# Forward stage of a fused spectral and spline network on 8 cores: input in four transfers a pair, weight pieces by columns

## The chip, the cores and the metric

The kernel runs on 8 cores of one Trainium2 chip, every core with the same program and data of its own in memory. The time is that of the slowest core, in device microseconds. All cores read the whole input and all of layer 0's weights; each produces 8 of the 64 output images.

## The reference, cut to what matters

```python
x = x + L0(gn(x))   # rfftn over (64, 64, 64) padded to 127 each, 16 modes kept at each corner,
                    # per mode a 32 x 32 complex product with w1..w4, irfftn, cut to 64^3
x = x + L1(gn(x))   # cubic spline bases of each value, a weight per channel and base
x = x + L2(gn(x))   # 3 x 3 convolution of sign(x) with sums of sign(W), plus bias
x = x + L3(gn(x))   # rfft2, 32 x 32 modes, a 32 x 32 product per mode, irfft2
```

`x` is (64, 64, 64, 32) float32, 33.5 MB; `gn` normalises each depth image in 16 groups of 2 channels. Layer 0 mixes all images, so each core transforms all 64 of them.

## The kernel before

Three phases follow one another. `phase_forward` (lines 239 to 537) transforms all 64 images over height and width, two images (a "pair") at a time, 32 pairs, and gathers their group statistics. `phase_depth` (from line 540) transforms over depth, multiplies with the weights (64 "halves" of 2 MB, 128 rows of 16 KB) and transforms back over depth. `phase_images` does the rest for the core's own 8 images.

A pair is a tile of 128 partitions (64 heights times 2 images) by 2048 floats (64 widths times 32 channels), 1 MB. Six such buffers `X` lie in places that later hold weights: the names `L_once<-in_x` and `L_w<-in_x` in the trace are both input loads. SP issues them (`load`, line 283). Each buffer has a semaphore of its own in `x_in`; POOL (line 373), ACT (line 337) and DVE (line 388) wait for it, POOL and ACT to copy the pair into channel order in one of two buffers `XN`, DVE for the statistics (`bn_stats`, line 391). PE multiplies from `XN` over height (`over_h`, line 470), ACT keeps the rows (line 317), PE goes over width (`over_w`, line 481), and DVE adds the results into the modes (line 401). The load of pair s + 6 is issued once POOL, ACT and DVE have used pair s (`used`, lines 286 to 288).

Behind the loads of every second pair SP issues one piece of a half's weights (`load_piece`, line 225, at the steps in `PIECE_AT`), 12 in all: the first three halves in quarters. A quarter is every fourth row of the half, 32 rows of 16 KB. Behind the last pair come four more halves in quarters, 16 pieces, as buffers come free. The semaphore of a half counts 16 for each piece, and PE in the depth stage waits for all four. The rest of the weights is loaded in the depth stage, a half at a time (line 222), when PE has used an earlier one.

At the start SP issues, in this order: pair 0, a table, pair 1, a table, pair 2, three tables, pairs 3 to 5, four tables; then the loop over the pairs.

Of the kernel before, what the change touches and what calls it, by code (L numbers as in the profile page):

```python
# [38 lines left out]
ROW = W * C  # L39
# [144 lines left out]
class Layer0:  # L184
# [37 lines left out]
        eng.dma_start(self.weights_of(half)[:, :], self.weights[half]).then_inc(self.w_in[self.place(half)[0]], 16)  # L222

    def load_piece(self, eng, half, piece):
        eng.dma_start(self.weights_of(half)[piece::self.PIECES], self.weights[half][piece::self.PIECES]
                      ).then_inc(self.w_in[self.place(half)[0]], 16)

    def loaded(self, half):
# [4 lines left out]
def phase_forward(nc, x, consts, l0):  # L233
# [5 lines left out]
    with ExitStack() as ctx:  # L239
        pl = Places(nc, ctx, "A")  # L240
        BUFS = 6

        early, last, (once, ordered) = l0.w_buf[l0.EARLY], l0.w_buf[l0.EARLY + 1], l0.once
        X = [tile[:, half * ROW:(half + 1) * ROW] for tile in (once, early, last) for half in range(2)]
# [11 lines left out]
        x_in = [pl.sem(f"x_in{p}") for p in range(BUFS)]  # L256
# [3 lines left out]
        xv = x.rearrange("(n d) h w c -> n h d (w c)", d=PAIR)  # L260
# [3 lines left out]
        MEAN_AT = {st.BATCH * q + 9: q for q in range(3)}  # L264
        VAR_AT = {st.BATCH * q + 11: q for q in range(3)}
        OURS = 14
        FULL = 8 * KHP * PAIR
        CHUNKS = 2 * M
        RING = [*P_h, *P_z[0], *P_z[1]]
# [3 lines left out]
        def put_back(eng, e, copy, c):  # L273

            j, quad = divmod(c, 2)
            eng.wait_ge(s_t, 2 * j + 2)
            copy(by_depth[:, j].rearrange("p a c g k r -> p (a c) g (k r)")[:, :, 4 * quad:4 * quad + 4],
                 RING[c % len(RING)][:, :].rearrange("p (g n q) -> p n g q", g=4, n=4)).then_inc(s_back[e], 1)

        @block.sync  # L280
        def _(sp):
            def load(s):
                sp.dma_start(X[s % BUFS], xv[s]).then_inc(x_in[s % BUFS], 16)

            def used(n):
                sp.wait_ge(s_order, len(BANKS) * (n + 1))
                sp.wait_ge(s_order_act, n + 1)
                sp.wait_ge(st.s_bn, n + 1)

            load(0)  # L290
            sp.dma_start(fh[:], consts["fh0"]).then_inc(s_const, 16)
            load(1)
            sp.dma_start(fw[:], consts["fw0"]).then_inc(s_const, 16)
            load(2)
            for dst, name in ((st.avg, "avg0"), (st.mine, "mine0"), (ident, "ident")):
                sp.dma_start(dst[:], consts[name]).then_inc(s_stat_in, 16)
            for s in range(3, BUFS):
                load(s)
            for dst, name in ((l0.fd, "fd0"), (l0.ed, "ed0"), (l0.diag, "diag8"), (l0.box, "box0")):
                sp.dma_start(dst[:], consts[name]).then_inc(l0.tables_in, 16)  # L300
            for s in range(NP - BUFS):
                used(s)
                load(s + BUFS)
                if s in PIECE_AT:
                    l0.load_piece(sp, *PIECE_AT[s])
            for half, n in ((l0.EARLY, NP - 5), (l0.EARLY + 1, NP - 3), (l0.RING, NP - 1), (l0.RING + 1, None)):
                if n is not None:
                    used(n)
                else:
                    sp.wait_ge(s_h, len(BANKS) * NP)  # L310
                for piece in range(l0.PIECES):
                    l0.load_piece(sp, half, piece)

        @block.scalar
        def _(act):
            def copy(dst, src):
                return act.activation(dst, src, ACT.Copy)  # L317

            def keep_rows(n, b):

                lo, hi = BANKS[b]
                act.wait_ge(s_h, len(BANKS) * n + b + 1)
                if b == 0 and n >= 2:
                    act.wait_ge(s_w, n - 1)
                copy(rows[n % 2][:, lo:hi].rearrange("p g r f -> p (g r f)"),
                     P_h[b][:, 0:(hi - lo) * 2 * PAIR * KHP]).then_inc(s_rows, 1)

            def keep_turned(n):

                act.wait_ge(s_w, n + 1)  # L330
                if n >= 2:
                    act.wait_ge(s_z, 2 * (n - 1))
                copy(turn[n % 2][:, :], P_z[n % 2][1][:, 0:FULL]).then_inc(s_turn, 1)

            def order_last(n):

                act.wait_ge(x_in[n % BUFS], 16 * (n // BUFS + 1))
                if n >= 2:
                    act.wait_ge(s_h, len(BANKS) * (n - 1))
                copy(XN[n % 2][:, 2 * OURS:].rearrange("p c w -> p w c"),  # L340
                     X[n % BUFS].rearrange("p (w c) -> p w c", c=C)[:, :, 2 * OURS:]).then_inc(s_order_act, 1)

            def square_deviations(q):

                act.wait_ge(st.s_dev, q + 1)
                if q >= 1:
                    act.wait_ge(st.s_pvar, q)
                act.activation(st.dev2[:], st.dev[:], ACT.Square, scale=math.sqrt(2 * W)).then_inc(st.s_dev2, 1)

            order_last(0)  # L350
            for s in range(NP + 1):
                if s < NP:
                    keep_rows(s, 0)
                if s >= 1:
                    keep_turned(s - 1)
                if s + 1 < NP:
                    order_last(s + 1)
                if s - 1 in MEAN_AT:
                    square_deviations(MEAN_AT[s - 1])
                if s == NP:  # L360
                    square_deviations(3)
                if s < NP:
                    keep_rows(s, 1)
                    keep_rows(s, 2)
            for c in range(0, CHUNKS, 2):
                put_back(act, "act", copy, c)

        @block.gpsimd
        def _(pool):
            pool.memset(warm[:], 1.0).then_inc(s_warm, 1)  # L370
            pool.memset(st.mhalf[:], -0.5).then_inc(st.s_mh, 1)
            for n in range(NP):
                pool.wait_ge(x_in[n % BUFS], 16 * (n // BUFS + 1))
                by_channel = X[n % BUFS].rearrange("p (w c) -> p c w", c=C)
                for b, (lo, hi) in enumerate(BANKS):
                    if n >= 2:
                        pool.wait_ge(s_h, len(BANKS) * (n - 2) + b + 1)
                    hi = min(hi, OURS)
                    pool.tensor_copy(XN[n % 2][:, 2 * lo:2 * hi], by_channel[:, 2 * lo:2 * hi]).then_inc(s_order, 1)  # L379
            pool.wait_ge(st.s_mh, 1)  # L380
            pool.wait_ge(st.s_ve, 1)
            pool.tensor_tensor(l0.rstd[:], st.ve[:], st.mhalf[:], ALU.pow).then_inc(st.s_root, 1)

        @block.vector
        def _(dve):
            def statistics(s):

                dve.wait_ge(x_in[s % BUFS], 16 * (s // BUFS + 1))
                by_group = X[s % BUFS].rearrange("p (w a b c) -> p w a c b", a=G // 2, b=2, c=2)
                for pair in range(G // 2):  # L390
                    ins = dve.bn_stats(st.bn[:, s, pair, :], by_group[:, :, pair])  # L391
                ins.then_inc(st.s_bn, 1)

            def spectra(n):
# [3 lines left out]
                for sign, op in ((0, ALU.add), (1, ALU.subtract)):  # L398
                    straight, turned = [t[:, 0:FULL].rearrange("p (g h d) -> p g h d", g=8, d=PAIR)[:, :, sign:sign + M]
                                        for t in (P_z[n % 2][0], turn[n % 2])]  # L400
# [52 lines left out]
        def _(pe):  # L453
# [20 lines left out]
            def over_w(n):  # L474
# [4 lines left out]
                for ri in range(2):  # L479
                    for half in range(2):  # L480
                        ins = pe.matmul(P_z[n % 2][ri][half * 64:half * 64 + 64, 0:FULL], fw[:, ri],  # L481
                                        rows[n % 2][:, half * 8:half * 8 + 8, ri], start=True, stop=True,
# [1518 lines left out]
def build(nc, args, consts, out):  # L2001

    def scratch(name, shape):
        return nc.dram_tensor(name, shape, F32).ap()

    images = scratch("images", [4, OWN, 2, KH // 4, KW * C])
    spectra3 = scratch("spectra3", [PARTS, M3, G, 2, 2, PART_PAIRS * PAIR * M3])
    mixed = scratch("mixed", [PARTS, M3, 4, 2, PART_PAIRS * PAIR, M3 // 4 * C])
    params = (args["L1_conv_grid"], args["L1_conv_W"], args["L2_conv_W"], args["L2_conv_b"])
    with ExitStack() as kept:  # L2010
        with ExitStack() as ctx:
            with ExitStack() as once:
                l0 = Layer0(nc, ctx, once, args["L0_conv_w"])
                phase_forward(nc, args["x"], consts, l0)
            keep = LayerConstants(nc, kept, ctx, consts, params)
            phase_depth(nc, l0, keep, images)
        phase_images(nc, args["x_own"], keep, args["L3_conv_W"], images, spectra3, mixed, out)
# [57 lines left out]
```

## Time and profile before

| | us |
|---|---|
| median of 3 runs | 856.94 |
| lowest, highest | 855.61, 857.45 |
| the profiled execution | 859.96 |
| its span, first to last instruction of the slowest core (core 6) | 858.2 |
| spans of the eight cores | 845.8 to 858.2 |

| engine | busy us | share of the span |
|---|---|---|
| PE | 636.4 | 74% |
| PE weight load | 420.1 | 49% |
| DVE | 539.4 | 63% |
| ACT | 280.5 | 33% |
| POOL | 279.5 | 33% |

DMA moved 211.31 MB in 47000 packets, 246 GB/s over the span. The shares are means over phases that have different limits, so the rows below are taken by stretches. A packet in the trace is what one of the 16 DMA engines moves at a time, here a row of the transfer; the completions of a transfer are packets of 4 bytes too.

### The profile page before, as it was taken

How to read it: one execution, taken by the hardware profiler on the slowest of the kernel's cores; microseconds unless marked ns; L12 is line 12 of the kernel's file. 1: busy time of each engine (PE TensorE's matmuls, PEld its weight loads, DVE VectorE, ACT ScalarE, POOL GpSimd, SP SyncE). 2: the span in 40 equal slices, each digit the busy share in tenths (PEclk: the TensorE clock that was granted, in tenths of full speed). 3: DMA queues.
4: the chain of work that ended last, by engine and by line, in shares of the span. 5: the costliest groups of instructions: out<-in, count | busy, mean ns of one | idle time of the engine just before them, and what ended most of it. 6: DMA issues, size and time to landing. Idle time of an engine off the chain costs nothing. (4 is left out here: it accounts for less than half of the span.)

```text
span 858.2 us, 20966 instructions; the slowest of 8 cores (845.8 to 858.2 us)
## 1 busy us (share of the span) xinstructions
PE 636.4 (74%) x8935; PEld 420.1 (49%) x8935; DVE 539.4 (63%) x1084; ACT 280.5 (33%) x467; POOL 279.5 (33%) x300
## 2 busy tenths in 40 slices
PE   8878788779556676657766655647899989999667
PEld 4666676746424343334434323335245443457566
DVE  2987777888725466566655486415888788744214
ACT  3555454421301110111111011003768666743111
POOL 5898884596999000000000000005322224110000
PEclk9999998879956776786677778757899999999788
DMA  8999998349999999999999999445493335543543
GB/s 262 324 338 338 334 310 299 98 171 324 299 326 340 337 339 340 347 339 331 342 341 344 336 337 338 173 126 169 113 228 101 104 79 144 153 126 91 110 148 150
DMA packets 47000, 211.31 MB, mean 246 GB/s; under 512 B 16488, under 2 KB 27080, under 8 KB 33468
## 3 DMA queue, kind: packets, MB, share of 16 engines
q1 hardware_dynamic: 39462, 199.83, 71.6%
q0 software_dynamic: 2528, 6.25, 2.7%
q10 hardware_dynamic: 4918, 3.89, 1.6%
q8 instruction: 71, 1.16, 0.5%
q14 instruction: 21, 0.17, 0.1%
HBM read 183.22 MB, written 9.44 MB: 225 GB/s over the span
## 5 line engine op out<-in xcount | busy, mean ns | idle before, releaser
L780 PE MATMUL B_pm<-L_w,B_sz 128*32 128x256 f32 x1984 | 169.3, 501 | 123.7 <-DMA L_w<-in_L_conv_w 120.6
L780 PEld LDWEIGHTS B_pm<-L_w,B_sz 128*32 128x32 f32 x1984 | 75.3, 136 | 199.9 <-issue 95.5
L699 DVE TENSOR_TENSOR B_cross<-B_pm,L_diag 128x1024 f32<-128x1024 f32 x63 | 77.2, 1225 | 127.0 <-PE B_pm L780 125.4
L666 ACT ACTIVATE B_sz<-B_pd 32x256 f32<-32x256 f32 x128 | 47.8, 374 | 223.0 <-PE B_pd L754 220.3
L582 POOL DMA_DIRECT2D K_im<-B_y x2 | 1.4, 683 | 281.1 <-ACT B_y L666 281.1
L470 PE MATMUL A_ph<-A_fh,L_once 128*64 128x68 f32 x2048 | 75.2, 230 | 20.7 <-issue 13.3
L470 PEld LDWEIGHTS A_ph<-A_fh,L_once 128*64 128x64 f32 x2048 | 72.7, 142 | 28.6 <-issue 15.2
L704 DVE TENSOR_REDUCE B_r<-B_cross 128x128 f32<-128x1024 f32 x63 | 76.9, 1220 | 2.2
L379 POOL COPY L_once<-L_w 128x768 f32<-128x768 f32 (+2 forms) x60 | 71.6, 1240 | 9.9 <-DMA L_w<-in_x 5.7
L1383 ACT ACTIVATE C_square<-C_wk,K_shut 128x2048 f32<-128x2048 f32 x32 | 63.2, 1995 | 7.5 <-DVE C_wk L1532 6.2
L754 PEld LDWEIGHTS B_pd<-L_fd,L_modes 64*128 64x128 f32 x512 | 57.5, 308 | 16.1 <-issue 16.1
L754 PE MATMUL B_pd<-L_fd,L_modes 64*128 64x128 f32 x512 | 60.6, 399 | 5.4 <-DVE L_modes L599 5.4
L1768 PE MATMUL C_pu<-C_square,K_cb 128*32 128x512 f32 x384 | 53.3, 626 | 12.2 <-DVE C_ub L1545 11.4
L734 DVE COPY B_sz<-B_pd 32x256 f32<-32x256 f32 x120 | 50.8, 423 | 17.7 <-PE B_pd L754 14.4
L317 ACT ACTIVATE A_rows<-A_ph 128x340 f32<-128x340 f32 (+1 forms) x96 | 44.6, 482 | 37.9 <-PE A_ph L470 37.3
L391 DVE BATCH_NORM_STATS2 A_bn<-L_w 128x6 f32<-128x256 f32 x160 | 54.0, 410 | 0.0
L1775 PE MATMUL C_pf<-C_square,K_ca 128*32 128x512 f32 x384 | 52.7, 617 | 0.0
L379 POOL COPY L_once<-L_once 128x768 f32<-128x768 f32 (+2 forms) x36 | 42.9, 1245 | 12.7 <-DMA L_once<-in_x 12.0
L666 ACT ACTIVATE B_y<-B_py 128x128 f32<-128x128 f32 x32 | 8.9, 277 | 114.2 <-PE B_py L794 113.9
L481 PE MATMUL A_pz<-A_rows,A_fw 128*64 128x272 f32 x256 | 40.8, 434 | 4.9 <-issue 3.8
L596 POOL TENSOR_TENSOR L_modes<-L_modes,B_part 128x256 f32<-128x256 f32 x60 | 43.3, 743 | 2.4
L1532 DVE TENSOR_SCALAR C_wk<-C_copies,K_low,K_high 128x2048 f32<-128x2048 f32 x32 | 43.9, 1401 | 0.0
(196 smaller groups left out, 968.1 us busy)
## 6 DMA issues: line engine op xcount, KB each, us to landing
L_w<-in_L_conv_w SPq DMA_DIRECT2D x56, 2048.0 KB, 27.5
L_w<-in_x SPq DMA_DIRECT2D x20, 1024.0 KB, 16.7
L_once<-in_x SPq DMA_DIRECT2D x12, 1024.0 KB, 14.4
L_w<-in_L_conv_w SPq DMA_DIRECT2D x20, 512.0 KB, 15.1
C_copies<-C_xt SPq DMA_DIRECT2D x40, 128.0 KB, 4.1
L_once<-in_L_conv_w SPq DMA_DIRECT2D x8, 512.0 KB, 9.5
C_four<-in_x_own SPq DMA_DIRECT2D x4, 1024.0 KB, 10.2
C_copies<-in_L_conv_W SPq DMA_DIRECT2D x2, 2048.0 KB, 9.2
```

Source lines behind the costliest of these rows:

```text
L379: pool.tensor_copy(XN[n % 2][:, 2 * lo:2 * hi], by_channel[:, 2 * lo:2 * hi]).then_inc(s_order, 1)
L391: ins = dve.bn_stats(st.bn[:, s, pair, :], by_group[:, :, pair])
L470: ins = pe.matmul(P_h[b][c2 * 64:c2 * 64 + 64, (g - lo) * width:(g - lo + 1) * width], XN[n % 2][:, 2 * g + c2], fh[:, :], start=True, sto ...
L666: return act.activation(dst, src, ACT.Copy)
L699: dve.tensor_tensor(cross[:], P_m[half][:, :].rearrange("p (n b) -> p n b", b=8), l0.diag[:].unsqueeze(1).broadcast_to([128, 128, 8]), ALU ...
L704: dve.tensor_reduce(R[t % 2][:, 2 * half:2 * half + 2].rearrange("p k s o -> p (k s o)"), cross[:], AX_X, ALU.add).then_inc(s_r, 1)
L734: operands(dve, lambda d, s: dve.tensor_copy(d, s), 1, t // 2 + 1)
L754: ins = pe.matmul(P_d[:, kg * 128:kg * 128 + 128], by_depth[rows, 4 * quad:4 * quad + 4, :, :, :, kw, ri] .rearrange("p j a c g -> p (j a ...
L780: ins = pe.matmul(P_m[half][kg * 32:kg * 32 + 32, at:at + 256], SZ[kw % 2][:, 2 * half + k2, hh * 4 + kg, 2 * s:2 * s + 2] .rearrange("p r ...
L1383: act.activation(QK[n % 4], WK[n % 3], ACT.Square, bias=shut[:, n % KG:n % KG + 1]).then_inc(s_q, 1)
L1768: ins = pe.matmul(PU[w4 * C:w4 * C + C, :], CB[:, g], QK[n % 4][:, w4 * 512:w4 * 512 + 512], start=(g == 0), stop=(g == KG - 1), tile_posi ...
L1775: ins = pe.matmul(PF[w4 * C:w4 * C + C, :], CA[:, g], QK[n % 4][:, w4 * 512:w4 * 512 + 512], start=(g == 0), stop=(g == KG - 1), tile_posi ...
```

## The change

Each pair's load is issued as four transfers of 512 floats a row, into the same buffer and counted on the same semaphore; the three engines that wait for a pair wait for 64 in place of 16 a turn. A piece of weights is now a quarter of the columns of a half (128 rows of 4 KB) and no longer every fourth row. Four pieces still make a half.

```diff
     def load_piece(self, eng, half, piece):
-        eng.dma_start(self.weights_of(half)[piece::self.PIECES], self.weights[half][piece::self.PIECES]
+        columns = slice(piece * 4096 // self.PIECES, (piece + 1) * 4096 // self.PIECES)
+        eng.dma_start(self.weights_of(half)[:, columns], self.weights[half][:, columns]
                       ).then_inc(self.w_in[self.place(half)[0]], 16)
...
+        RUN = 512
+        LOAD = 16 * ROW // RUN
...
             def load(s):
-                sp.dma_start(X[s % BUFS], xv[s]).then_inc(x_in[s % BUFS], 16)
+                for at in range(0, ROW, RUN):
+                    sp.dma_start(X[s % BUFS][:, at:at + RUN], xv[s][:, :, at:at + RUN]).then_inc(x_in[s % BUFS], 16)
...
-                act.wait_ge(x_in[n % BUFS], 16 * (n // BUFS + 1))
+                act.wait_ge(x_in[n % BUFS], LOAD * (n // BUFS + 1))
...
-                pool.wait_ge(x_in[n % BUFS], 16 * (n // BUFS + 1))
+                pool.wait_ge(x_in[n % BUFS], LOAD * (n // BUFS + 1))
...
-                dve.wait_ge(x_in[s % BUFS], 16 * (s // BUFS + 1))
+                dve.wait_ge(x_in[s % BUFS], LOAD * (s // BUFS + 1))
```

The order on SP from the start of the program, before (`in_x` is the input, `in_L_conv_w` a piece of weights, `table_...` a constant; the shape is that of the destination):

```order
L283 DMA L_once<-in_x 128x1x2048
L291 DMA A_fh<-table_fh 128x68
L283 DMA L_once<-in_x 128x1x2048
L293 DMA A_fw<-table_fw 128x128
L283 DMA L_w<-in_x 128x1x2048
L296 DMA A_avg<-table_avg 128x128
L296 DMA A_mine<-table_mine 128x32
L296 DMA A_ident<-table_ident 128x128
L283 DMA L_w<-in_x 128x1x2048 x3
L300 DMA L_fd<-table_fd 128x256
```

The same place on SP after the change:

```order
L287 DMA L_once<-in_x 128x1x512 x4
L295 DMA A_fh<-table_fh 128x68
L287 DMA L_once<-in_x 128x1x512 x4
L297 DMA A_fw<-table_fw 128x128
L287 DMA L_w<-in_x 128x1x512 x4
L300 DMA A_avg<-table_avg 128x128
L300 DMA A_mine<-table_mine 128x32
L300 DMA A_ident<-table_ident 128x128
L287 DMA L_w<-in_x 128x1x512 x12
L304 DMA L_fd<-table_fd 128x256
```

Nothing has changed places; each load is four issues, so each table has more issues ahead of it. In the loop over the pairs, on SP too, three rounds before (a round is two pairs and a piece):

```order
L283 DMA L_once<-in_x 128x1x2048 x2
L225 DMA L_w<-in_L_conv_w 32x4096
L283 DMA L_w<-in_x 128x1x2048 x2
L225 DMA L_w<-in_L_conv_w 32x4096
L283 DMA L_w<-in_x 128x1x2048 x2
L225 DMA L_w<-in_L_conv_w 32x4096
```

The same three rounds of SP after the change:

```order
L287 DMA L_once<-in_x 128x1x512 x8
L226 DMA L_w<-in_L_conv_w 128x1024
L287 DMA L_w<-in_x 128x1x512 x8
L226 DMA L_w<-in_L_conv_w 128x1024
L287 DMA L_w<-in_x 128x1x512 x8
L226 DMA L_w<-in_L_conv_w 128x1024
```

A round of two pairs and a piece is 9 issues in place of 3, still with one wait at the head of each pair. The instructions of the other engines keep their order.

## Rows read from the trace of the kernel before

**Rows 1.** The page: the span and the DMA engines' busy tenths in 40 slices.

```profile
span 858.2 us, 20966 instructions; the slowest of 8 cores (845.8 to 858.2 us)
...
DMA  8999998349999999999999999445493335543543
```

**Rows 2.** Stretches: start:end, length, busy us (instructions) by engine, granted clock, DMA share, GB/s.

```profile
2.00:20.00 18.00, 15.38 (x200) 9.24 (x200) 3.12 (x10) 4.55 (x12) 10.56 (x9) 1.00 0.94 287
20.00:98.00 78.00, 62.25 (x1336) 52.53 (x1334) 66.63 (x203) 40.70 (x95) 67.92 (x58) 0.96 0.99 333
...
157.00:180.00 23.00, 14.47 (x132) 12.31 (x130) 19.15 (x28) 8.50 (x18) 16.46 (x16) 0.75 0.02 8
...
300.00:560.00 260.00, 167.32 (x1718) 97.52 (x1708) 155.33 (x255) 32.99 (x94) 0.74 (x1) 0.74 0.95 323
```

**Rows 3.** POOL in order of time: start, us, work [idle before it <- what ended it].

```profile
81.70 7.08 POOL L379 COPY L_once<-L_once 128x768 f32<-128x768 f32 x6 [2.05 <-DMA L_once<-in_x]
...
97.86 5.15 POOL L379 COPY L_once<-L_w 128x768 f32<-128x768 f32 x4 [0.29 <-DMA L_w<-in_x]
104.02 2.09 POOL L379 COPY L_once<-L_w 128x640 f32<-128x640 f32 x2 [1.00 <-PE A_ph L470]
...
130.94 7.25 POOL L379 COPY L_once<-L_once 128x768 f32<-128x768 f32 x6
```

**Rows 4.** Line 283, the 32 input loads: issue time, and from issue to landing.

```profile
L283 SPq DMA_DIRECT2D L_w<-in_x x20: 535/535/722, 3.6 to 111.7; - x20
...
DMA to landing us min/median/max: 6.9/16.3/19.5
```

**Rows 5.** Line 283 from 115 to 125 us, the last two loads.

```profile
DMA to landing us min/median/max: 12.1/12.5/12.9
```

**Rows 6.** SP's issues in order of time: start, us, count at the end.

```profile
6.78 2.20 SPq L283 DMA_DIRECT2D L_w<-in_x  x3
...
12.44 0.44 SPq L300 DMA_DIRECT2D L_box<-table_box  x1
19.70 3.13 SPq L283 DMA_DIRECT2D L_once<-in_x  x2
...
25.56 3.81 SPq L283 DMA_DIRECT2D L_w<-in_x  x2
...
35.96 0.66 SPq L225 DMA_DIRECT2D L_w<-in_L_conv_w  x1
...
102.21 0.70 SPq L225 DMA_DIRECT2D L_w<-in_L_conv_w  x1
...
142.11 5.13 SPq L225 DMA_DIRECT2D L_once<-in_L_conv_w  x8
```

**Rows 7.** SP's waits up to 165 us: total us, times, longest.

```profile
SPq L288 <- DVE A_bn L391: 97.2, 29, 9.8
```

**Rows 8.** DMA queues from 20 to 98 us: packets, MB, share of 16 engines.

```profile
q1 hardware_dynamic: 3833, 25.79, 98.0%
q8 instruction: 10, 0.16, 0.8%
```

**Rows 9.** DMA queues from 260 to 560 us.

```profile
q1 hardware_dynamic: 6922, 96.53, 94.3%
q10 hardware_dynamic: 1728, 0.79, 0.9%
```

**Rows 10.** DMA queues from 185 to 250 us.

```profile
q1 hardware_dynamic: 4263, 20.59, 96.4%
```

**Rows 11.** DMA from 98 to 147 us in 40 slices: busy tenths, GB/s.

```profile
DMA  9989999999999999999999932109699968989999
GB/s 301 375 294 375 308 334 361 314 334 348 354 321 341 321 334 395 334 321 334 321 294 348 328 167 87 47 0 201 227 415 428 415 187 308 294 254 428 415 361 415
```

**Rows 12.** PE from 98 to 150 us: two of five pieces behind issue stalls.

```profile
102.57 0.39 PE L481 MATMUL A_pz<-A_rows,A_fw 128*64 128x272 f32 x1 [2.09 <-issue]
...
143.00 0.94 PE L470 MATMUL A_ph<-A_fh,L_once 128*64 128x68 f32 x21 [1.74 <-issue]
```

## The prediction

> **What bounds the kernel now.** I read first which core and which clock, then the slices of the page, then stretches of the forward stage, then who waited for whom at the head of each pair. The slowest core's span is 858.2 us [rows 1]; around it lie 1.8 us, since the profiled execution took 859.96 us, 3.0 us over the median of 856.94 us. In the 40 slices the 16 DMA engines are at nine tenths or more from the second to the sixth slice, drop to 3 and 4 in slices 8 and 9, and are full again up to slice 25 [rows 1]. The forward stage is the part before the dip, the depth stage the part behind it. In the dip (157 to 180 us) the DMA share is 0.02 [rows 2]: weights have been prefetched, and nothing can be loaded until buffers come free. So a forward stage that ends later by d moves everything behind it by d, and no transfer of the forward stage is left open that could be late in a new way.
>
> Within the forward stage the table of stretches has two regimes. From 20 to 98 us the DMA share is 0.99 at 333 GB/s, while PE is busy 62 of 78 us, DVE 67 and POOL 68 [rows 2]: DMA is the only one without idle time. POOL, the first reader of each pair, confirms it: up to 97.86 us nearly every second pair's copies start the moment that pair's transfer lands, with idle times of 2.05 and 0.29 us ended by the DMA (two of ten such waits from 20 us on) [rows 3]. From 97.86 us on no copy waits for a transfer: the waits are for PE [rows 3]. The last two loads are issued at 115.10 and 118.4 us and land 12.9 and 12.1 us later, so the last at 130.5 us [rows 5]; POOL takes the last six copies, two pairs, from 130.94 us for 7.25 us [rows 3], so the last pair's start at about 134.6 us, 4.1 us after its data. Hence the point to price is the landing of the 23rd pair at 97.8 us; behind it compute paces the stage, and a delay present there stays.
>
> **Part one: four times as many issues on SP.** The order of SP keeps its rows; each 1 MB load becomes four of 256 KB. An issue takes 0.535 us alone [rows 4]; behind another it is 0.64 us (eight in 5.13) to 0.73 (three in 2.20) [rows 6]. Two pairs and a piece of weights now need 0.54 + 8 x 0.64 = 5.7 us of SP, where eight rounds of two pairs from 35.96 to 102.21 us [rows 6] take 8.3 us each, and SP spends 97.2 us in 29 waits for the statistics [rows 7]. That idle time hides it; the only other issues in this queue are the pieces of weights counted in. With pairs at their closest, 3.27 us apart (3.81 less 0.54, at 25.56 us [rows 6]), two pairs would be 6.5 us, still over 5.7.
>
> At the head there is no wait to hide it: 24 issues instead of 6 ahead of the tables, 18 more at 0.7 us = 12.6 us, so SP is free for the seventh pair not at 12.9 us but at about 25.5, and the wait that ended at 19.70 [rows 6] is over before that. That pair is issued some 6 us later. Does the DMA starve? A load takes 16.3 us in the median from issue to landing because others stand ahead of it [rows 4]; at 287 GB/s from 2 us [rows 2] the 6.3 MB of six loads and 0.7 MB of tables last until 2 + 24.4 = 26.4 us, about when the seventh pair's first piece enters the queue. For single pieces, 262 KB every 0.7 us is 374 GB/s, above the 287 that the DMA moves in this stretch, so the six loads themselves land as before. I take 0.5 us for a short gap near 26 us; the bounds are -0.5 (first pieces start earlier) and +2 us (issues slower still).
>
> **Part two: smaller pieces of rows.** Each load moved 128 rows of 8 KB; now 512 rows of 2 KB. A piece of weights moved 32 rows of 16 KB; now 128 of 4 KB. No trace row shows a saturated stream of 2 KB packets, so the price per packet is bounded. Take engine time as a per MB and b per packet. From 20 to 98 us: 0.980 x 16 x 78 = 1223 us for 25.79 MB and 3833 packets [rows 8]; from 260 to 560 us: 0.943 x 16 x 300 = 4526 us for 96.53 MB and 6922 packets [rows 9]. Solved for both: b = 7 ns. A second source is the ACT queue of the latter stretch: 43 us for 0.79 MB and 1728 packets [rows 9], of which 29 us are bytes at the undisturbed rate (428 GB/s in slices late in the stage, with large packets [rows 11]), so 8 ns a packet. The stretch of 185 to 250 us, full of tables with rows of 512 B and 1 KB, gives with the first one 1003 us for 20.59 MB and 4263 packets [rows 10], b = 22 ns. Lower bound: 0, if a shared memory is the limit and the engines only wait.
>
> Packets added (8 pieces of weights fall in this time) up to the landing of the 23rd pair: 23 x 384 = 8832 of data, 8 pieces x 96 = 768, and 23 x 3 x 16 = 1104 completions, together 10,700. At 7.5 ns that is 80 us of engine time over 16 engines: 5.0 us. The engines move 333 of 428 GB/s [rows 2, 11], so 22% of their time is stall, which I take for what the cores cause one another; all of them ask less now, and I let that share of the price go: 3.9 us. Both ends stay for the range: 0 and 22 ns x 10,700 / 16 = 14.7 us. I choose near 7.5 ns because two of the three sources say so.
>
> The Trainium skill (DMA: Bandwidth & Descriptors, Why small descriptors are slow (HBM only)) has a fixed overhead of about 3 cycles a packet beside one for each 32 bytes. As an estimate from that page, 4 x 67 cycles against 259 are 3.5% more, or 3.4 us on the 96 us up to the 23rd landing. The sign agrees with the positive b of the trace. The same page (Specifications) holds 512 B to be enough for line rate; by that the whole change costs 0, which is the first rival.
>
> **Part three: waits.** The waits for 16 become waits for 64, still one at the head of each pair. All four pieces must have landed, so no engine starts earlier. Nothing is gained or lost: 0. The pieces behind the last pair (16 of them, the last eight from 142.11 us [rows 6]) land before 157 us, under the idle stretch [rows 2]; that cover is 23 us long.
>
> **Sum.** 0.5 + 3.9 + 0 = 4.4 us. On the profiled execution's 859.96 us that gives 864.4; on the median it gives 861.3, say 861 us, 0.5% slower. About 0.2% (1.7 us) is what can be told from no change.
>
> **The rivals.**
> Sharing absorbs the price. For it: 333 GB/s in one stage and, at a share of 0.95, 323 in the other [rows 2], with rows of twice the size, against 428 in undisturbed slices [rows 11]: the limit looks like that of shared memory, not of the engine. Against it: the fitted b is above zero. Time: 857.
>
> The other side, faster: PE's stalls shrink. PE stops now and then for about 2 us with nothing that it waits for ("issue"), and the instruction queue q8 moves packets of 16 KB meanwhile (10 in 78 us [rows 8]); I take these stops for waits on instructions. In the DMA-bound regime these stalls cost nothing; from 98 us to the end of the loop they are 2.09, 0.44, 1.98, 0.88 and 1.74, 7.1 us in five stalls, first and last shown [rows 12], and there PE paces POOL. If a fetch waits for data packets ahead of it, packets of a quarter of the size let it through sooner; halving the stalls gives 3.5 us: 853.4. It decides only if part two costs less than what it saves by 1.7 us. Against it: the stall at 143.00 us is 1.74 long although the stretch behind 120 us has room on the engines (slices at 0 to 6 tenths [rows 11]). The Trainium skill (the same page, Queues, rings and completion order) has an engine go round the queue rows by packets; that would let a fetch in after one shorter packet, and no run here shows it yet.
>
> Reading a quarter of each 8 KB row at a time upsets the memory. Then a packet costs nearer 22 ns than 7: +8 to +15 us, 868 as its middle. For it: the stretch with tables. Against it: those have packets of another kind, near the start of a stage.
>
> That the change does not do what it says is hardly possible: the program's order shows every row split.
>
> **How the numbers follow.** Forecast (+2 to +7 us) 0.45; memory upset 0.15; absorbed 0.24; faster 0.16. So slower 0.60, same 0.24, faster 0.16. The range leaves out half of the faster case and the end of the upset one: 853.5 to 870.
>
> **What would show it.** In the profile after: DMA share 0.99 from 20 to 98 us at about 320 GB/s (320 or less: part two; 333: absorbed); the POOL copies of the 23rd pair start near 102 us rather than 97.86; 128 issues with SP still waiting for statistics some 50 us; the first copies at 7.7, 12.7 and 16.2 us as now (later: part one is wrong); PE's stalls of 2 us with unchanged lengths (shorter: the rival). The depth stage should be the same length, only shifted. The forecast is wrong if POOL no longer waits for the transfers, or if the rate is above 333.

## The result, and the profile after

The changed kernel takes 868.65 us in the median of 4 runs (866.89 to 870.85) against 857.2 (855.61 to 859.71), a ratio of 1.0124 with a 95% interval of 1.0091 to 1.0158: 10.6 us slower, between 7.8 and 13.5. The medians themselves differ by 11.5 us, which lies in this interval; where a loss is named below, it is the ratio's. The forecast was 4.4 us slower, 861 us, in a range of 853.5 to 870. The direction was right and the time lies inside the range, but the likeliest value missed more than half of the loss.

The profile of the changed kernel, slowest core (core 6 again), against [rows 1]:

```profile
span 869.1 us, 21062 instructions; the slowest of 8 cores (843.3 to 869.1 us)
...
DMA  7999999817999999999999999935594416443453
GB/s 207 254 259 297 310 281 290 307 70 236 333 276 327 347 342 347 343 342 338 339 344 330 345 342 342 345 93 152 149 214 113 124 33 187 128 148 79 120 153 142
DMA packets 63512, 211.31 MB, mean 243 GB/s; under 512 B 18024, under 2 KB 28616, under 8 KB 54972
```

The same 211.31 MB go in 63512 packets in place of 47000. The first eight slices, the forward stage, move 207 to 310 GB/s; from slice 13 to 26, in the depth stage, it is 327 to 347, as from 300 to 560 us before (323). So the loss is made before the dip. The stretches, to be read beside [rows 2] (length, busy us by engine, granted clock, DMA share, GB/s):

```profile
2.00:20.00 18.00, 14.48 (x136) 7.48 (x136) 1.03 (x4) 2.89 (x7) 8.77 (x8) 1.00 0.90 243
20.00:98.00 78.00, 57.29 (x1172) 47.53 (x1170) 58.69 (x177) 35.43 (x82) 55.66 (x48) 0.91 0.93 272
...
120.00:157.00 37.00, 25.36 (x537) 21.03 (x533) 27.62 (x83) 16.58 (x39) 29.05 (x25) 0.95 0.99 295
```

Two things happened. The DMA moves less per busy time (295 GB/s at a share of 0.99, where it was 333), and it isn't busy all the time: 0.90 in place of 0.94 at the head, 0.93 in place of 0.99 behind it. POOL, in order of time, against [rows 3]:

```profile
39.64 7.15 POOL L383 COPY L_once<-L_once 128x768 f32<-128x768 f32 x6 [4.62 <-DMA L_once<-in_x]
49.13 3.53 POOL L383 COPY L_once<-L_w 128x768 f32<-128x768 f32 x3 [2.35 <-DMA L_w<-in_x]
...
116.23 3.55 POOL L383 COPY L_once<-L_w 128x768 f32<-128x768 f32 x3 [2.02 <-DMA L_w<-in_x]
...
152.88 7.08 POOL L383 COPY L_once<-L_once 128x768 f32<-128x768 f32 x6 [2.37 <-DMA L_once<-in_x]
```

A line of six copies is two pairs. The seventh pair's copies start at 39.64 us behind a wait of 4.62 (33.30 before). The 23rd pair's start at 116.23 us (97.86 before), and unlike before the transfers pace the stage up to the last pairs: a wait of 2.37 us still stands at 152.88 us. SP's waits and the issues at the head say how the feeding changed; up to 180 us, and then in order of time:

```profile
SPq L292 <- DVE A_bn L395: 12.1, 2, 8.5
SPq L287 <- POOL L_once L383: 11.7, 16, 1.6
```

```profile
7.58 4.33 SPq L287 DMA_DIRECT2D L_w<-in_x  x4
...
13.91 10.16 SPq L287 DMA_DIRECT2D L_w<-in_x  x12
...
26.47 9.48 SPq L287 DMA_DIRECT2D L_once<-in_x  x8
```

SP waited 97.2 us for the statistics before [rows 7]; now 12.1, and 11.7 for POOL's copies (3.8 before). An issue is 0.85 us at the head (twelve in 10.16) and 1.2 behind it (eight in 9.48), where the forecast had 0.7 and 0.64, from three issues of whole loads and from eight of weight pieces [rows 6].

A single core is a poor measure here, since the cores now end the stage at 165 to 183 us, where it was 159 to 164. The table below is worked out from the trace of each kernel, as means over the eight cores: the start of POOL's first copy of the 4th, 23rd and 32nd pair, and the end of the last transpose, which ends the forward stage. Each kernel has one profiled execution; before has two, the second on another chip.

| kernel | 4th | 23rd | 32nd | end of stage | GB/s, 20 to 98 us | ratio to before (95%) |
|---|---|---|---|---|---|---|
| before | 20.1, 20.1 | 97.3, 98.1 | 133.7, 134.6 | 162.6, 165.4 | 334, 334 | 1; 0.9996 (0.9969 to 1.0024) |
| changed | 24.0 | 110.4 | 150.0 | 175.8 | 292 | 1.0124 (1.0091 to 1.0158) |
| loads only | 25.1 | 112.3 | 150.7 | 176.1 | 294 | 1.0119 (1.0065 to 1.0173) |
| four transfers, whole rows | 21.4 | 99.0 | 135.9 | 167.0 | 327 | 1.0019 (0.998 to 1.0058) |
| one transfer, 2 KB packets | 21.5 | 102.3 | 140.2 | 167.5 | 308 | 1.0035 (0.9999 to 1.0072) |
| one transfer, 8 KB, same kind of layout | 20.5 | 97.9 | 135.1 | 165.9 | 330 | 0.9999 (0.9974 to 1.0024) |
| two transfers, 4 KB | 21.9 | 105.0 | 141.0 | 168.0 | 317 | 1.0037 (1.0004 to 1.007) |
| pieces only | 20.6, 20.5 | 103.1, 103.4 | 139.5, 140.1 | 168.2, 167.4 | 319, 318 | 1.004 (1.0006 to 1.0075), 1.0043 (1.0015 to 1.0071) |
| only later loads split | 20.9 | 105.5 | 143.9 | 169.4 | 305 | 1.0072 (1.0036 to 1.0107) |
| only first six split | 24.0 | 101.5 | 138.7 | 169.2 | 328 | 1.0052 (1.0019 to 1.0085) |
| half the issues on ACT | 23.8 | 118.8 | 153.9 | 181.9 | 281 | 1.0183 (1.0136 to 1.0231) |

Against the mean of the two executions of before, the changed kernel ends the stage 11.8 us later, which is the measured loss (10.6 us) within its interval. The agreement is not as good as it looks: a core's time from there to its last instruction is 682 us in the mean in the changed kernel, 690 and 684 in the two executions of before, so in these profiles the mean core ends 6.8 us later and only the slowest 11.7. Times in us are compared only through the ratio, since the chips differ: before took 857, 867.6, 859.2 and 866.5 us in the four sessions.

### The profile page after: what moved, and what is told of

The parts are those of the page before. It is cut to its first block and busy times, and to the rows that moved or that the text cites. A ratio compares the mean times of both kernels' runs of the same rounds, so it can differ in the third digit from the quotient of the medians.

```text
span 869.1 us, 21062 instructions; the slowest of 8 cores (843.3 to 869.1 us)
## 1 busy us (share of the span) xinstructions
PE 637.0 (73%) x8935; PEld 417.7 (48%) x8935; DVE 541.0 (62%) x1084; ACT 280.9 (32%) x467; POOL 279.5 (32%) x300
## 2 busy tenths in 40 slices
DMA packets 63512, 211.31 MB, mean 243 GB/s; under 512 B 18024, under 2 KB 28616, under 8 KB 54972
## 3 DMA queue, kind: packets, MB, share of 16 engines
q10 hardware_dynamic: 4918, 3.89, 1.5%
## 5 line engine op out<-in xcount | busy, mean ns | idle before, releaser
L784 PE MATMUL B_pm<-L_w,B_sz 128*32 128x256 f32 x1984 | 171.2, 505 | 121.2 <-DMA L_w<-in_L_conv_w 118.0
L474 PE MATMUL A_ph<-A_fh,L_once 128*64 128x68 f32 x2048 | 77.4, 232 | 38.4 <-POOL L_once L383 31.1
L758 PEld LDWEIGHTS B_pd<-L_fd,L_modes 64*128 64x128 f32 x512 | 57.4, 309 | 15.8 <-issue 15.8
L1772 PE MATMUL C_pu<-C_square,K_cb 128*32 128x512 f32 x384 | 53.2, 623 | 11.5 <-DVE C_ub L1549 11.5
L395 DVE BATCH_NORM_STATS2 A_bn<-L_once 128x6 f32<-128x256 f32 x96 | 32.4, 411 | 22.3 <-DMA A_ident<-table_ident 19.0
L405 DVE TENSOR_TENSOR L_modes<-A_pz,A_turn 128x256 f32<-128x256 f32 x64 | 24.0, 418 | 33.5 <-ACT A_turn L321 33.3
```

The lines of the kernel that those rows point to most:

```text
L474: ins = pe.matmul(P_h[b][c2 * 64:c2 * 64 + 64, (g - lo) * width:(g - lo + 1) * width], XN[n % 2][:, 2 * g + c2], fh[:, :], start=True, sto ...
L758: ins = pe.matmul(P_d[:, kg * 128:kg * 128 + 128], by_depth[rows, 4 * quad:4 * quad + 4, :, :, :, kw, ri] .rearrange("p j a c g -> p (j a ...
L784: ins = pe.matmul(P_m[half][kg * 32:kg * 32 + 32, at:at + 256], SZ[kw % 2][:, 2 * half + k2, hh * 4 + kg, 2 * s:2 * s + 2] .rearrange("p r ...
L1772: ins = pe.matmul(PU[w4 * C:w4 * C + C, :], CB[:, g], QK[n % 4][:, w4 * 512:w4 * 512 + 512], start=(g == 0), stop=(g == KG - 1), tile_posi ...
```

## The experiments

Theory "issues": four times as many transfers cost SP and the queues time, so the DMA is fed too slowly. Theory "packets": rows of 2 KB cost engine time wherever they are. Theory "quarters of a row": reading a quarter of each row at a time upsets the memory.

**Loads split, pieces as before.** The changed kernel with the old `load_piece`.

```diff
-        eng.dma_start(self.weights_of(half)[:, columns], self.weights[half][:, columns]
+        eng.dma_start(self.weights_of(half)[piece::self.PIECES], self.weights[half][piece::self.PIECES]
```

> The loads in four transfers of 512 columns, the pieces of weights by rows as before. The change as a whole was 11.5 us slower. If the loads carry it (theories 'issues' and 'packets' alike), this is 10 to 12 us slower than before, near 868 us. If the pieces by columns carry a share, it is less, and the piece-only kernel shows the rest.

Ratio 1.0119: as far as the intervals can tell, the loads carry the whole loss.

**Pieces by columns, loads whole**, run twice.

```diff
+        columns = slice(piece * 4096 // self.PIECES, (piece + 1) * 4096 // self.PIECES)
-        eng.dma_start(self.weights_of(half)[piece::self.PIECES], self.weights[half][piece::self.PIECES]
+        eng.dma_start(self.weights_of(half)[:, columns], self.weights[half][:, columns]
```

> The loads whole as before, the pieces of weights as quarters of the columns. The number of issues is that of before, packets are 96 more a piece (2688 more in all). Theory 'issues': no change, within 1 us of before. Theory 'packets' at 7.5 ns each: 8 pieces up to the 23rd pair, 768 packets, 0.4 us. Both say 857 to 858 us; 3 us or more would say that rows cut in columns cost for a reason of their own.

> Only the pieces of weights by columns, once more on another chip or in another hour, since 0.4% with an interval from 0.06 to 0.75% did not settle it. If the pieces cost something of their own, the 23rd pair starts at 101 us or later again (103 in the first run, 97 to 98 before), with packets of 4 KB at 240 ns or more where half a packet of 8 KB is 193; the whole is 3 us and more slower. If the first run was chance: within 1.5 us of before.

1.004 and 1.0043, some 3.6 us, and the 23rd pair 5.5 us late both times. So both theories missed here: only 96 packets more a piece, and a loss as large as that of all loads in 2 KB packets (below). In the traces (30 to 98 us, mean of all cores) a 4 KB packet takes 249 ns among 8 KB ones, where a quarter of a 16 KB packet was 196. In the changed kernel, among 2 KB packets, it takes 215. A small packet may pay for large neighbours in other queues or engines. Or it is the order of reading: a piece by columns takes a quarter of each 16 KB row, which is what the theory "quarters of a row" names, and the number of transfers is that of before. No run separates the two. Beside split loads the pieces cost nothing more that the ratios can tell (1.0124 against 1.0119).

**Four transfers of whole rows**, every fourth row of the pair each.

```diff
-                for at in range(0, ROW, RUN):
-                    sp.dma_start(X[s % BUFS][:, at:at + RUN], xv[s][:, :, at:at + RUN]).then_inc(x_in[s % BUFS], 16)
+                for a in range(4):
+                    sp.dma_start(X[s % BUFS][a::4], xv[s][a // 2::2, a % 2:a % 2 + 1]).then_inc(x_in[s % BUFS], 16)
```

> Each load in four transfers, but every fourth row whole (32 rows of 8 KB each): four issues, the packets of before. Pieces as before. Theory 'issues' (each transfer costs SP and the queues a fixed time, so the DMA is fed too slowly): as slow as the changed kernel, 865 to 869 us, with SP's issues again above 0.8 us in the mean. Theory 'packets' (the 2 KB rows cost): within 2 us of before, 857 to 859 us, issues near 0.6 us.

1.0019, an interval that holds 1, and the 23rd pair 1.3 us late. The number of issues alone is cheap. Its issues, from the line of the load:

```profile
L286 SPq DMA_DIRECT2D L_w<-in_x x80: 468/594/1621, 7.0 to 112.4; - x80
```

Issues of 32 rows take 0.594 us in the median, not the 0.726 of the changed kernel, whose transfers have 128 (means over all cores and loads 0.63 and 0.85 us):

```profile
L287 SPq DMA_DIRECT2D L_w<-in_x x80: 534/726/2333, 7.6 to 134.3; - x80
```

**One transfer in packets of 2 KB, and its control in packets of 8 KB.** The input lies in rows of its own in memory, with a gap behind every 2 KB, or behind every 8 KB.

```diff
-                sp.dma_start(X[s % BUFS], xv[s]).then_inc(x_in[s % BUFS], 16)
+                sp.dma_start(X[s % BUFS].rearrange("p (q r) -> p q r", q=4), x[s][:, :, 0:512]).then_inc(x_in[s % BUFS], 16)
...
+    rows = np.zeros((NP, 128, 4, 528), np.float32)
```

> One transfer for each load, but in packets of 2 KB: the input lies in a layout of its own in memory in which a gap of 64 bytes follows every 2 KB, so rows can't be moved whole. Pieces as before. Theory 'issues': as fast as before, 856 to 859 us. Theory 'packets': 3 to 12 us slower, 860 to 869 us, with the DMA at 300 GB/s or less from 20 to 98 us though its share stays at 0.98 or more. Theory 'quarters of a row upset the memory': as before, since the four parts of a row are read one after another.

> The control for the kernel with one transfer in 2 KB packets: the input in a layout of its own in memory, but each row of 8 KB whole with a gap behind it, one transfer a load. If the layout does nothing, this is within 0.3% of before, and the 23rd pair starts at 97 to 98 us in the mean of the cores (102.3 with 2 KB packets). If it lies at 101 or more, the layout and not the packet was slow.

The control is as fast as before (0.9999). With 2 KB packets the 23rd pair is 4.6 us late. The whole is 0.35% slower, with an interval that just holds 1. The queue of its slowest core from 20 to 98 us (packets, MB, share), beside [rows 8]:

```profile
q1 hardware_dynamic: 10561, 23.80, 97.1%
```

Engine time is 0.971 x 16 x 78 = 1212 us for 23.80 MB, 50.9 us a MB, where it was 47.4. The four parts of a row are read one after another here, so this price is not that of quarters. One difference is left that the control does not cover: the 2 KB rows start every 2112 bytes, three of four of them not at a multiple of 256, where the rows of the control and the quarters of the split loads all do; part of the price may be that. By the mean packet (103.6 ns for 2 KB, 385 for 8 KB, all cores, 30 to 98 us) it is (4 x 103.6 - 385) / 3 = 9.8 ns a packet. The forecast's 7.5 ns was near. Its discount of 22% for shared stalls was not borne out: up to the 23rd pair this kernel adds 8832 packets, at 7.5 ns 4.1 us, discounted 3.2; it came 4.6 us late.

**Two transfers of 4 KB rows** (`RUN = 1024`, pieces by rows).

> Each load in two transfers of 1024 columns (4 KB rows), pieces by rows. Theory 'the loss grows smoothly with the number of transfers and packets': about a third of the loss of four transfers, 3 to 4 us slower than before, 23rd pair near 102 us. Theory 'there is a threshold between 4 and 2 KB or in the number of issues': within 1.5 us of before.

1.0037, 23rd pair at 105.0 us. No threshold, but no smooth growth either: it adds a third of the packets (128 a load where rows of 2 KB add 384), and the 23rd pair is later than with one transfer of 2 KB packets. Two transfers of whole-length rows were not tried.

**Only the later loads split, and only the first six.**

```diff
             def load(s):
+                if s < BUFS:
+                    sp.dma_start(X[s % BUFS], xv[s]).then_inc(x_in[s % BUFS], 16)
+                    return
```

The second has `s >= BUFS` in its place; the counts waited for follow.

> The first six loads whole, every later one in four transfers of 512 columns; pieces by rows as before. It splits the loss between the head and the saturated stretch. Theory 'the head': the fourth pair's copies start at 20 us as before (24 to 25 with all loads split), which gives back 4 us and more of some 10. Theory 'rate': the stretch behind the head is as slow as with all loads split (4th to 23rd pair in 86 us against 77), 6 to 9 us slower than before in the whole.

> The first six loads in four transfers, all later ones whole; pieces by rows. Theory 'the head counts by itself': fourth pair at 24 to 25 us, the rest at the pace of before, 4 to 5 us slower in the whole. If the delay at the head is taken up later, under 2 us slower.

The two parts stand apart. With the first six split the fourth pair starts at 24.0 us, 3.9 late, and from there to the 23rd it takes 77.5 us, the pace of before. The stretches of that kernel show the loss at the head and the rate of before behind it:

```profile
2.00:20.00 18.00, 13.46 (x130) 7.06 (x130) 0.69 (x3) 2.89 (x7) 8.55 (x8) 0.98 0.87 235
20.00:98.00 78.00, 62.75 (x1292) 53.53 (x1290) 63.17 (x194) 39.48 (x91) 65.21 (x55) 0.89 1.00 331
```

A share of 0.87 and 235 GB/s at the head, then 331. That is 0.52%, 4.5 us. With only the later loads split the head is whole (20.9 us) and the 4th to the 23rd pair take 84.6 us against 77.5: 0.72%, 6.2 us. The two add up to 10.7 us, each with some 3 us either way; all loads split cost 1.19%, 10.3 us at 867.6.

**Half the issues on ACT.** From the seventh pair on ACT issues two of the four transfers once it has passed the copy of the next pair; SP issues the other two.

```diff
+                    for at in range(ROW // 2, ROW, RUN):
+                        act.dma_start(X[n % BUFS][:, at:at + RUN], xv[n + BUFS][:, :, at:at + RUN]).then_inc(x_in[n % BUFS], 16)
```

> As with all loads split and pieces by rows, but from the seventh pair on two of each load's four transfers are issued by ACT. Theory 'SP can't issue fast enough': the DMA share returns to 0.99 and the stretch from the 4th to the 23rd pair shortens from 87 us to 81 or less (the price of 2 KB packets alone, as with one transfer a load), 4 us or more faster than all loads split. Theory 'the engines themselves lose at small transfers': within 2 us of all loads split, issues on SP get shorter but the rate stays near 293 GB/s.

Slower by 1.83%, and the 4th to the 23rd pair take 95.0 us against 87.1 with all of them on SP. An issue still takes 0.83 us in the mean of all cores. SP was relieved: on the slowest core it waits 46.2 us for the statistics, against 10.2 with all loads on SP. So splitting the issues is no cure. That SP's own time is not what limits the later stretch is likely but not shown by this, since ACT's later turn in its own stream may delay the second halves.

**Idle time at the end of the forward stage.**

```diff
+            pool.wait_ge(s_z, 2 * NP)
+            for n in range(20):
+                pool.wait_ge(s_warm, n + 1)
+                pool.memset(warm[:], 1.0).then_inc(s_warm, 1)
...
             pe.wait_ge(s_z, 2 * NP)
+            pe.wait_ge(s_warm, 21)
```

> The kernel before with an idle time put in at the end of the forward stage: PE waits, ahead of the transposes, for a chain of 20 short fills on POOL that starts when the last pair's spectra are done (about 11 to 14 us). Nothing is loaded less or more. Theory 'a delay of the forward stage passes to the end one to one': slower by the whole of the added idle time, 11 to 14 us. Theory 'later stages give part of it back' (a cooler PE, cores out of step): 4 us and more less than that, and the depth stage and what follows are shorter than in the kernel before.

PE, in order of time:

```profile
163.47 1.94 PE L514 MATMUL A_ph<-A_ident,L_modes 128*128 128x128 f32 x8 [13.08 <-POOL A_warm L383]
```

The same place in the kernel before:

```profile
147.92 1.97 PE L510 MATMUL A_ph<-A_ident,L_modes 128*128 128x128 f32 x8 [1.36 <-DVE L_modes L401]
```

All cores show 1.4 us before and 13.1 here, so 11.7 us were added. The whole is 1.0155 (1.0119 to 1.0191) of before, 13.4 us with 10.3 to 16.5. That is one to one within the interval; by its lower end at most 1.4 us can come back later.

## Why the prediction missed its size

The sum was 4.4 us: 0.5 for the issues and 3.9 for the packets. Measured were 4.5 us for the first six loads and 6.2 for the later ones. So the direction and the bottleneck were right, and two terms were too small: the one for the head by some 4 us, the one for the packets by some 2.

**What bounds the kernel** held as a reading: the forward stage is paced by DMA, its end shifts everything behind it, and the idle kernel shows the shift one to one. One sentence failed: that the landing of the 23rd pair is the point to price and compute paces the stage behind it. That was so only while the transfers were fast enough. In the changed kernel the waits for transfers go on to the last pairs, and the delay grows from 12.7 us at the 23rd pair to 15.8 at the 32nd; 4 us of it are given back at the stage's end, in part since POOL is less ahead of DVE there (DVE's last statistics end 8.3 us behind POOL's start of the 32nd pair before, 5.9 in the changed kernel). By luck 11.8 us is near the 12.7 at the point that was priced.

**Part one, the issues** is the step with the largest error for its size. The sum had 0.5 us for the head; the head alone cost 3.9 us at the fourth pair and 4.5 us in the end. The forecast said the first copies would start at 7.7, 12.7 and 16.2 us; on core 6 they start at 8.6, 13.1 and 18.3. Two premises failed. An issue at the head takes 0.85 us and more, with single ones of 2.2 to 2.3 us, not 0.7: a price read from three issues of whole loads was used for 24 issues of short rows. And the check of supply against the average of 287 GB/s left no room: 262 KB every 0.85 us is 308 GB/s, less what the five small tables between them take, so the DMA share falls to 0.90 and the rate to 243 (0.85 and 229 in the mean of all cores, where it was 0.93 and 290). Neither the number of transfers (4th pair at 21.4 us) nor the packets (21.5 us) does this alone; it takes four transfers of 128 short rows each, which are quarters of a row here. In the loop the cover of 97 us of SP's waits was seen rightly, and was almost used up (12.1 us of it left, where some 50 were forecast).

**Part two, the packets.** The price of 3.9 us was the term of the sum nearest to its cause: packets of 2 KB in one transfer make the 23rd pair 4.6 us late. For the packets of that kernel the price without the discount gives 4.1 us, with it 3.2, so the discount went the wrong way. The larger part is what the sum did not have. From the 4th to the 23rd pair before takes 77.5 us, four transfers alone 77.6, 2 KB packets alone 80.8, both together 84.6 with a whole head and 87.1 with a split one. So 3.3 us are the packets', and 3.8 to 6.3 us more come with both together. What these are made of can be read from the traces, as means over the cores, from the start of the 4th pair's copies to that of the 23rd's:

| kernel | us | MB moved | engine time, us a MB | share |
|---|---|---|---|---|
| before, two executions | 77.2, 77.9 | 25.8, 26.0 | 47.6, 47.7 | 0.99, 0.99 |
| one transfer, 2 KB packets | 80.8 | 24.9 | 50.9 | 0.98 |
| only later loads split | 84.6 | 25.7 | 51.6 | 0.98 |
| loads only | 87.1 | 26.2 | 52.1 | 0.98 |

The engines are hardly less busy; a MB takes 0.7 to 1.2 us more engine time than in one transfer, and 0.8 to 1.3 MB more is moved before the 23rd pair can be copied. At 50.9 us a MB on 16 engines the latter alone is 2.4 to 4.2 us, about two thirds of the difference. Why more is moved ahead of the pair is open, and so is why a MB takes longer: small transfers and reading by quarters of a row came together in every kernel that shows it. The mean packet of 2 KB is 106 to 110 ns in the split kernels, not 103.6; worked out like the 9.8 ns above, that is 13 to 18 ns a packet.

The Trainium skill (DMA: Bandwidth & Descriptors, Why small descriptors are slow (HBM only)) led to an estimate of 3.5% more engine time. Here four packets of 2 KB took 4 x 103.6 / 385 = 7.6% more than one of 8 KB, in the kernel with one transfer. The rule of the Trainium skill (the same page, Specifications) that 512 B is enough for line rate did not hold for this stream: rows of 2 KB moved 308 GB/s where rows of 8 KB moved 330 in the control.

**Part three, the waits** cost nothing that shows. The pieces of weights by columns, taken in with the packets at 0.4 us, cost 3.6 us by themselves and nothing that shows beside split loads; that the sum did not suffer from the error is chance.

**The rivals.** Sharing absorbs the price: refuted by the one transfer in 2 KB packets, 308 GB/s at a share of 0.98. Memory upset by quarters: its time (+8 to +15 us) is what came, and its reason is neither shown nor refuted. Reading row by row costs the packets' share all the same, and 4.5 us lie at the head, where the engines were idle more. But the rest came only in kernels that read parts of rows, the pieces by columns among them; a kernel with four small transfers whose 2 KB rows lie one after another was not tried. PE's stalls shrink: their length did not. PE late in the stage of the changed kernel, to be read with [rows 12]:

```profile
147.88 0.39 PE L474 MATMUL A_ph<-A_fh,L_once 128*64 128x68 f32 x5 [2.06 <-issue]
157.18 1.76 PE L474 MATMUL A_ph<-A_fh,L_once 128*64 128x68 f32 x26 [3.89 <-issue]
```

2.06 and 3.89 us are as long as the longest of before, or longer. Over all cores, from 20 to 165 us, stalls of this kind over 1 us last 1.8 us in the mean before and 2.3 in the changed kernel. There are fewer of them, 20 against 96, in a kernel in which PE waits more for data; they bought no time that shows.

## What to carry to other kernels

Where a stage is paced by its transfers, keep the rows long, and do not cut transfers and rows at once: four transfers of whole rows cost 0.2% here, within the noise, and one transfer of short rows 0.35%, hardly clear of it, but four of short rows 1.2%. Price an issue from a train as long as the planned one and with rows like the planned ones, and check the head apart, where no wait hides them. When transfers get slower, ask again up to which point they pace the stage; a slack read from the old trace is gone.

## What the runs showed of the hardware

- A transfer's issue on SP depends on how its rows lie: 128 rows of 8 KB one after another in memory took 0.328 us in the median, the same in the input's layout 0.535, 512 rows of 2 KB in one transfer 2.011 us (the `L_w` loads; 0.749 in the `L_once` loads of that kernel). The control with rows of 8 KB, then the kernel with rows of 2 KB:

```profile
L282 SPq DMA_DIRECT2D L_w<-in_x_rows x20: 327/328/759, 2.6 to 111.0; - x20
```

```profile
L282 SPq DMA_DIRECT2D L_w<-in_x_rows x20: 546/2011/4490, 3.4 to 112.0; - x20
```

  One long issue a load still fed the queue well: the share stayed at 0.98.
- 4 KB packets among 8 KB ones took 249 ns each, among 2 KB ones 215.
- With ACT issuing half of the later transfers the same stream moved 281 GB/s against 294; ACT's own order may be part of that.
